# Expert blocks of 128 slots instead of 256, in a one-core decoder layer with a mixture of experts

## The edit

A block has 128 slots instead of 256, so BLOCKS becomes (8192 + 8 x 127) // 128 = 71, with 9088 slots in all (before: 39 blocks, 9984 slots). The order on TensorE becomes: up of block j, transposes of block j+1, down of block j-1. The transposed rows, the gelu's result halves and the up product's banks exist twice, by the parity of the block. The gelu's results are split in two steps of four tiles each instead of four steps of two. GpSimd gathers four blocks ahead into four buffers, and an add waits for the add before it just ahead of its own issue, where before it waited for its own landing at the end. Each up matmul streams 128 columns instead of 256; the down matmuls still stream 256, and a block has 24 of them instead of 48. Two small tiles move to other memory.

```diff
@@ -33,8 +33,8 @@
-MB = 256
-MT = MB // P
+MB = 128
+assert MB == P
 BLOCKS = (2 * N + E * (MB - 1)) // MB
...
@@ -179,8 +179,8 @@
         key = carve_2([P, B * NT, E], F32)
-        behind = carve_2([P, 2 * MT * 2 * C], F16)
-        xg = behind.rearrange("p (u i c) -> p u i c", u=2, i=MT)
+        behind = carve_2([P, 4 * 2 * C], F16)
+        xg = behind.rearrange("p (u c) -> p u c", u=4)
         carve_r2 = carver(behind)
...
@@ -191,21 +191,21 @@
         last_block = carve_r2([P, 2, E], F32)
-        before = carve_r2([1, BLOCKS, E], F32)
+        before = weights[0:1, 0, 0, E - 1, 0:2 * BLOCKS * E].bitcast(F32).rearrange("p (n e) -> p n e", e=E)
         block_f = carve_r2([1, BLOCKS], F32)
-        slot_rows = sb("slot_rows", [SLOTS // P, P, 2], F32)
-        g_token = sb("g_token", [P, 2, MT], U32)
-        g_dest = sb("g_dest", [P, MT], U32)
-        g_share = sb("g_share", [P, MT], F32)
+        slot_rows = logits[0:SLOTS // P].rearrange("p t e -> p (t e)").rearrange("p (c o) -> p c o", o=2)
+        g_token = sb("g_token", [P, 4, 1], U32)
+        g_dest = sb("g_dest", [P, 2, 1], U32)
+        g_share = sb("g_share", [P, 2, 1], F32)
         token_id = sb("token_id", [P, B * NT], F32)
...
         carve_3 = carver(work_region)
-        xgT = carve_3([P, 2 * KC, MB], F16)
-        m_gelu = carve_3([P, 2, 2, MB], F32)
-        m_hi = carve_3([P, NF, MB], F16)
-        m_lo = carve_3([P, NF, MB], F16)
-        m_y = carve_3([P, 2, MT, C], F32)
+        xgT = carve_3([P, 2, 2 * KC, MB], F16)
+        m_gelu = carve_3([P, 2, NF // 2, MB], F32)
+        m_hi = carve_3([P, 2, NF, MB], F16)
+        m_lo = carve_3([P, 2, NF, MB], F16)
+        m_y = carve_3([P, 2, C], F32)
         bdn = carve_3([P, E, C], F32)
...
@@ -504,7 +504,7 @@
-            sp.wait_ge(added, 16 * MT * BLOCKS)
+            sp.wait_ge(added, 16 * BLOCKS)
             sp.dma_start(out.rearrange("b t c -> (b t) c"), res_dram[0:N, :]).then_inc(out_stored, 16)
...
@@ -988,48 +988,51 @@
-            def block_in(j):
+            def block_in(j, u):
                 dve.wait_ge(xgT_done, at(j, 1, 1))
-                nc.vector.tensor_copy(xgT[:].rearrange("p k t -> p (k t)"), half(7)).then_inc(xgT_ready, 1)
-            def block_split(j):
-                for q in range(NF // 2):
-                    dve.wait_ge(m_gelu_ready, at(j, NF, 2 * q + 2))
-                    g = m_gelu[:, q % 2]
-                    nc.vector.tensor_copy(m_hi[:, 2 * q:2 * q + 2, :], g).then_inc(m_hi_ready, 1)
-                    dve.wait_ge(m_hi_ready, at(j, NF // 2, q + 1))
-                    nc.vector.tensor_tensor(m_lo[:, 2 * q:2 * q + 2, :], g, m_hi[:, 2 * q:2 * q + 2, :], ALU.subtract).then_inc(m_lo_ready, 1)
-            def block_out(j, u, count):
+                nc.vector.tensor_copy(xgT[:, u].rearrange("p k t -> p (k t)"), half(6 + u)[:, 0:2 * KC * MB]).then_inc(xgT_ready, 1)
+            def block_split(j, u, q):
+                dve.wait_ge(m_gelu_ready, at(j, NF, NF // 2 * (q + 1)))
+                f = slice(q * NF // 2, (q + 1) * NF // 2)
+                nc.vector.tensor_copy(m_hi[:, u, f, :], m_gelu[:, q]).then_inc(m_hi_ready, 1)
+                dve.wait_ge(m_hi_ready, at(j, 2, q + 1))
+                nc.vector.tensor_tensor(m_lo[:, u, f, :], m_gelu[:, q], m_hi[:, u, f, :], ALU.subtract).then_inc(m_lo_ready, 1)
+            def block_out(j, u, landed):
                 e = nc.vector.value_load(block_expert[0:1, bass.ds(j, 1)], min_val=0, max_val=E - 1)
-                nc.vector.tensor_copy(g_share[:], slot_share[:, bass.ds(j * MT, MT)]).then_inc(g_share_ready, 1)
+                nc.vector.tensor_copy(g_share[:, u, :], slot_share[:, bass.ds(j, 1)]).then_inc(g_share_ready, 1)
                 dve.wait_ge(m_out_done, at(j, 1, 1))
-                if count is not None:
-                    dve.wait_ge(added, 16 * MT * count)
-                nc.vector.tensor_tensor(m_y[:, u], ps[:, 4 + u, :].rearrange("p (i c) -> p i c", i=MT),
-                                        bdn[:, bass.ds(e, 1), :].to_broadcast([P, MT, C]), ALU.add).then_inc(y_sum_ready, 1)
+                if landed is not None:
+                    dve.wait_ge(added, 16 * landed)
+                nc.vector.tensor_tensor(m_y[:, u], ps[:, 4 + u, 0:C], bdn[:, bass.ds(e, 1), :].rearrange("p o c -> p (o c)"),
+                                        ALU.add).then_inc(y_sum_ready, 1)
                 dve.wait_ge(g_share_ready, at(j, 1, 1))
...
                 dve.sem_inc(passed, 1)
-                for i in range(MT):
-                    ins = nc.vector.tensor_scalar(m_y[:, u, i, :], m_y[:, u, i, :], g_share[:, i:i + 1], None, ALU.mult)
-                ins.then_inc(y_out_ready, 1)
-            block_in(0)
-            block_split(0)
+                nc.vector.tensor_scalar(m_y[:, u, :], m_y[:, u, :], g_share[:, u, 0:1], None, ALU.mult).then_inc(y_out_ready, 1)
+            def turn(j, u, first=False, last=False):
+                block_split(j, u, 0)
+                if not last:
+                    block_in(j + 1, 1 - u)
+                block_split(j, u, 1)
+                block_out(j - 1, 1 - u, None if first else j - 2)
+            block_in(0, 0)
+            block_split(0, 0, 0)
+            block_in(1, 1)
+            block_split(0, 0, 1)
             dve.wait_ge(bdn_loaded, 16)
-            def pair(it, first):
+            turn(1, 1, True)
+            turn(2, 0, True)
+            with dve.Fori(1, BLOCKS // 2 - 1) as it:
                 for u in range(2):
-                    j = it * 2 + u + 1
-                    block_in(j)
-                    block_out(j - 1, u, None if first else j - 2)
-                    block_split(j)
-            pair(0, True)
-            with dve.Fori(1, BLOCKS // 2) as it:
-                pair(it, False)
+                    turn(it * 2 + u + 1, 1 - u)
+            turn(BLOCKS - 2, 1)
+            turn(BLOCKS - 1, 0, last=True)
             block_out(BLOCKS - 1, 0, BLOCKS - 2)
...
@@ -1225,22 +1228,22 @@
-            def block_gelu(j):
+            def block_gelu(j, u, first=False):
                 e = nc.scalar.value_load(block_expert[0:1, bass.ds(j, 1)], min_val=0, max_val=E - 1)
                 for f in range(NF):
-                    q = f // 2
-                    if f % 2 == 0:
-                        sc.wait_ge(mh_done, at(j, NF // 2, q + 1))
-                    if q >= 2 and f % 2 == 0:
-                        sc.wait_ge(m_lo_ready, at(j, NF // 2, q - 1))
-                    sc.sem_inc(passed, 1)
-                    nc.scalar.activation(m_gelu[:, q % 2, f % 2, :], ps[:, q, (f % 2) * MB:(f % 2 + 1) * MB], ACT.Gelu,
+                    q, z = f // (NF // 2), f % (NF // 2)
+                    if z == 0 and not first:
+                        sc.wait_ge(m_lo_ready, at(j, 2, q - 1))
+                    if z == 0:
+                        sc.wait_ge(mh_done, at(j, 2, q + 1))
+                        sc.sem_inc(passed, 1)
+                    nc.scalar.activation(m_gelu[:, q, z, :], ps[:, 2 * u + q, z * MB:(z + 1) * MB], ACT.Gelu,
                                          bias=bup[:, bass.ds(e, 1), f:f + 1].rearrange("p o n -> p (o n)")).then_inc(m_gelu_ready, 1)
-            block_gelu(0)
+            block_gelu(0, 0, True)
             with sc.Fori(0, BLOCKS // 2) as it:
                 for u in range(2):
-                    block_gelu(it * 2 + u + 1)
+                    block_gelu(it * 2 + u + 1, 1 - u)
...
@@ -1383,38 +1386,40 @@
-            def gather(j, u):
-                nc.gpsimd.tensor_copy(g_token[:, u, :], tokens_u[:, 0, bass.ds(j * MT, MT)]).then_inc(g_token_ready, 1)
+            def gather(j, r):
+                nc.gpsimd.tensor_copy(g_token[:, r, :], tokens_u[:, 0, bass.ds(j, 1)]).then_inc(g_token_ready, 1)
                 pool.wait_ge(g_token_ready, at(j, 1, 1))
                 pool.sem_inc(passed, 1)
-                for i in range(MT):
-                    nc.gpsimd.indirect_dma_start(xg[:, u, i, :], None, xh_dram,
-                                                 bass.IndirectOffsetOnAxis(g_token[:, u, i:i + 1], 0)).then_inc(gathered[u], 16)
-            def add(j, u):
-                nc.gpsimd.tensor_copy(g_dest[:], tokens_u[:, 1, bass.ds(j * MT, MT)]).then_inc(g_dest_ready, 1)
+                nc.gpsimd.indirect_dma_start(xg[:, r, :], None, xh_dram,
+                                             bass.IndirectOffsetOnAxis(g_token[:, r, :], 0)).then_inc(gathered[r], 16)
+            def add(j, u, first=False):
+                nc.gpsimd.tensor_copy(g_dest[:, u, :], tokens_u[:, 1, bass.ds(j, 1)]).then_inc(g_dest_ready, 1)
                 pool.wait_ge(g_dest_ready, at(j, 1, 1))
                 pool.wait_ge(y_out_ready, at(j, 1, 1))
+                if not first:
+                    pool.wait_ge(added, at(j, 16, 0))
                 pool.sem_inc(passed, 1)
-                for i in range(MT):
-                    nc.gpsimd.indirect_dma_start(res_dram, bass.IndirectOffsetOnAxis(g_dest[:, i:i + 1], 0),
```

(94 more changed lines are left out.)

## The computation

```python
scores = jax.nn.sigmoid(x_flat @ gate_w.T + gate_bias)            # 4096 x 8
top_scores, top_idx = jax.lax.top_k(scores, 2)
top_scores = top_scores / (top_scores.sum(-1, keepdims=True) + 1e-06)
w = jnp.zeros((T, E), x.dtype).at[jnp.arange(T)[:, None], top_idx].add(top_scores)
h1 = jnp.einsum('th,efh->etf', x_flat, Wu) + bu[:, None, :]
a1 = jax.nn.gelu(h1, approximate=False)
y = jnp.einsum('etf,ehf->eth', a1, Wd) + bd[:, None, :]
combined = jnp.einsum('te,eth->th', w, y)
shared = (jax.nn.gelu(x_flat @ sWu.T + sbu, approximate=False) @ sWd.T + sbd) * 0.1
return (combined + shared).reshape(b, s, h)
```

## Baseline

| | |
|---|---|
| time, median of 3 runs | 1570.03 us (1567.95 to 1575.16) |
| the profiled execution | 1567.95 us, span 1566.2 us |
| PE busy | 1286.6 us (82%) |
| DVE busy | 1061.1 us (68%) |
| POOL busy | 795.8 us (51%) |
| ACT busy | 740.4 us (47%) |
| granted TensorE clock, mean over the span | 0.933 of full speed |
| MB, BLOCKS, slots in all | 256, 39, 9984 |

### One profiled run, no edit

How to read it: one execution, slowest core, us unless ns; L and a number is a source line. 1 busy time by engine, 2 the same in 40 slices (tenths; PEclk the granted TensorE clock), 3 DMA queues, 4 the chain that set the end, 5 groups by cost and what they waited for, 6 DMA issues and landing times.

```text
span 1566.2 us, 34377 instructions
## 1 busy us (share of the span) xinstructions
PE 1286.6 (82%) x10106; PEld 860.7 (55%) x10107; DVE 1061.1 (68%) x2802; ACT 740.4 (47%) x1406; POOL 795.8 (51%) x1245
## 2 busy tenths in 40 slices
PE   4777878868777777787787799887899999999993
PEld 2335335344353353353433466555788888888883
DVE  7878888788788887887894565444456565656562
ACT  4554745665556546645555466464223232323230
POOL 5454653654545536545544417765355555555551
PEclk8799898998998989989988899999899999999997
DMA  4200301103003003021030335554223232322234
GB/s 131 69 1 14 109 0 54 68 0 114 8 0 122 0 18 104 0 74 48 0 108 15 139 128 130 148 134 124 54 47 47 47 47 47 46 44 47 46 47 124
DMA packets 60628, 98.06 MB, mean 63 GB/s; under 512 B 7583, under 2 KB 51053, under 8 KB 58045
## 3 DMA queue, kind: packets, MB, share of 16 engines
q1 hardware_dynamic: 43533, 76.80, 15.4%
q0 software_dynamic: 17024, 20.53, 8.3%
HBM read 70.11 MB, written 31.60 MB: 65 GB/s over the span
## 4 chain that ended last, share of the span: by engine, by line
PE 47%; DVE 20%; issue 12%; POOL 9%; ACT 7%; DMA 4%; DVEq 1%; ACTq 0%; SPq 0%; POOLq 0%
PE ps L1776 13%; PE ps L1762 13%; PE ps L1505 4%; POOL slot_dram L1355 3%; PE ps L1550 3%; DVE ps L635 3%; DMA work_region<-in_wu 3%; PE ps L1442 2%; ACT weights_region L1119 2%; DVE work_region L635 2%; PE ps L1493 2%; PE ps L1471 2%; ACT weights_region L1089 2%; PE ps L1695 2%; POOL rstd L1255 2%
## 5 line engine op out<-in xcount | busy, mean ns | idle before, releaser
L1237 ACT ACTIVATE work_region<-ps,bup 128x256 f32<-128x256 f32 x312 | 131.0, 471 | 319.7 <-PE ps L1762 315.0
L635 DVE CUSTOM_DVE_ANT_0 ps<-ps,work_region 128x512 f32<-128x512 f32 (+3 forms) x512 | 234.3, 526 | 13.7 <-PE ps L1471 13.2
L1776 PE MATMUL ps<-weights_region,work_region 128*128 x1872 | 218.4, 273 | 5.6 <-issue 1.0
L1762 PE MATMUL ps<-work_region,weights_region 128*128 128x256 f16 x1872 | 213.0, 274 | 1.1 <-DVE work_region L993 1.1
L1089 ACT ACTIVATE weights_region<-ps 128x512 f32<-128x512 f32 (+1 forms) x256 | 167.3, 700 | 67.8 <-PE ps L1493 63.1
L1776 PEld LDWEIGHTS ps<-weights_region,work_region 128*128 128x128 f16 x1872 | 177.5, 98 | 37.7 <-issue 16.6
L1762 PEld LDWEIGHTS ps<-work_region,weights_region 128*128 x1872 | 184.2, 98 | 23.6 <-issue 1.3
L1291 POOL TENSOR_SCALAR_AFFINE_SELECT weights_region<-weights_region 128x128 f32<-128x128 f32 x512 | 135.3, 297 | 82.1 <-ACT weights_region L1089 81.7
L1401 POOL DMA_INDIRECT res_dram<-work_region,g_dest x78 | 134.7, 1726 | 81.8 <-DVE work_region L1015 63.9
L1471 PE MATMUL ps<-weights_region 128*128 128x512 f16 (+3 forms) x512 | 136.9, 357 | 31.3 <-DVE work_region L635 28.6
L1255 POOL TENSOR_TENSOR rstd<-mv,minus_half 128x1 f32<-128x1 f32 x96 | 61.4, 642 | 144.2 <-DVE mv L529 144.2
(11 more groups left out here) (155 smaller groups left out, 2373.4 us busy)
## 6 DMA issues: line engine op xcount, KB each, us to landing
work_region<-in_x SPq DMA_DIRECT2D x16, 512.0 KB, 5.4
weights_region<-in_ctx SPq DMA_DIRECT2D x8, 1024.0 KB, 5.6
weights_region<-in_ctxT SPq DMA_DIRECT2D x8, 1024.0 KB, 7.7
work_region<-in_wu SPq DMA_DIRECT2D x8, 1024.0 KB, 7.0
work_region<-in_wd SPq DMA_DIRECT2D x8, 1024.0 KB, 8.6
x_dram<-work_region SPq DMA_DIRECT2D x8, 512.0 KB, 2.9
xh_dram<-work_region SPq DMA_DIRECT2D x8, 512.0 KB, 2.9
xt_dram<-work_region SPq DMA_DIRECT2D x8, 512.0 KB, 3.9
```

The lines of the kernel that those rows point to most:

```text
L635: ins = nc.vector.tensor_tensor_reduce(ps[:, 3 + r, c:c + w], ps[:, 3 + r, c:c + w], mask[:, T - w:T], 1.0, -BIG, ALU.add, ALU.max, mx[:, ...
L1237: nc.scalar.activation(m_gelu[:, q % 2, f % 2, :], ps[:, q, (f % 2) * MB:(f % 2 + 1) * MB], ACT.Gelu, bias=bup[:, bass.ds(e, 1), f:f + 1]. ...
L1762: ins = nc.tensor.matmul(ps[:, f // 2, (f % 2) * MB:(f % 2 + 1) * MB], weights[:, 0, w, bass.ds(e, 1), c:c + P].rearrange("p o n -> p (o n)"),
L1776: ins = nc.tensor.matmul(ps[:, 4 + u, i * C:(i + 1) * C], a[:, f, i * P:(i + 1) * P], weights[:, 1, w, bass.ds(e, 1), f * C:(f + 1) * C].r ...
```

## On the chip

New time over old: 1.1146, so slower.

The kernel takes 1747.12 us (median of 5 runs, 1744.90 to 1756.35) where the kernel before takes 1570.03 (median of 5, 1564.94 to 1575.16). The ratio over all of these runs is 1.1146, with a 95% interval of 1.1118 to 1.1175; the two medians alone give 1.113. It is 177 us slower, and 220 us slower than predicted. The profiled execution is the longest of the five, 1756.35 us. It reaches the expert blocks late: its first transpose starts at 1118.4 us, in the other traces with 71 blocks at 1100.5 to 1106.0.

A forecast was written before the change was run, and what follows sets the result against it. TensorE was taken to bound the expert stage: 5.6 us a block times 71 gives 397 us, some 401 with the ends, 42 less than before; with about 3 us more saved at the ends, 1527 us was predicted, range 1512 to 1565.

The forecast's parts named there:

- The size of a block's matmuls: Expert blocks on TensorE: 4 transposes 0.22 us, 48 up matmuls 2.65, 24 down matmuls 2.62; 5.6 us a block with loads.
- The pace of the up matmuls: Up product on TensorE: 48 matmuls of 128 columns at 55 ns each, the transposes' pace, 2.65 us a block.
- The register loads: TensorE's register loads in each block: 0.1 us left for them in the 5.6 us.
- The wait for the gelu's low half: Down product before: some 0.36 us a block of waiting, mostly for gelu's last low half; should vanish with down one block behind.
- GpSimd as the next limit: GpSimd's copies, gather and add: 4.8 us a block, 5.4 from add to add; slower landing could set the period.
- The rival: Up matmuls slower than transposes through own weight load and register address; break-even 70 ns, 1672 us at 98; slower: chance 0.10.

## Looking back

### Why the prediction was wrong

**Main cause.** The kernel became slower because TensorE's instruction stream, not its array, sets the pace of the smaller blocks. Each block brings two register loads and some 54 register calculations, 48 of them addresses of the expert's weights, whether it has 128 rows or 256. Before, 39 blocks of 256 rows hid them behind matmuls of 109 ns. Now 71 blocks carry them behind less array work: a block takes 8.64 us where its matmuls need 5.52. The traces show it directly: the 32 address calculations of an up product took 4.1 us of the stream before and 4.0 after, while its matmuls went from 5.24 us to work for 2.68, and so lasted 4.1. With the addresses fixed and nothing else changed (expert 0 for all, the loads kept) the kernel took 1524.29 us instead of 1747.12, and with only the up product's addresses fixed 1570.38.

**The size of a block's matmuls: right.** The forecast was 5.6 us a block, from transposes of 55 ns, up matmuls of the same pace and down matmuls of 109. With fixed addresses for both products it was 5.53 us (5.57 on the mean of four blocks), and the up matmuls came every 56 ns. The Trainium skill, in "TensorE: Matmul & The Clock Gate", section "Wait — 56ns, not 53.3ns?", gives 55.6 ns from start to start for back-to-back matmuls of 128 columns at the full clock. The trace agrees at fixed addresses (56 ns, granted clock 1.00); with addresses from registers, at the same clock, it was 85.

**The pace of the up matmuls: the step that failed.** The 55 ns were read from the transposes and given to the up product. But the transposes read at fixed addresses, and the up product at addresses that a register gives: two calculations for each three matmuls. In the trace of the changed kernel the calculations start 0.13 us apart, with one or two matmuls between, so 32 of them hold 48 matmuls to 4.1 us: 85 ns each. Taking the 32 out of a block took 2.40 us off it. At 256 columns the same calculations, at the same distance, were covered: three matmuls lasted 327 ns, and the stream needed some 255 for them. The price could have been read before the change. The old kernel's trace has the 32 calculations of an up product starting from 1305.4 to 1309.5 us, 4.1 us, which is the pace of 85 ns that the shorter matmuls then took.

**The register loads: mis-sized.** The sum had 0.1 us a block for them. No idle time stood at the loads in the trace before, but that told only that they were hidden. Now there is 1.1 us of idle time ahead of each up product, 1.6 ahead of every fourth. With one load instead of two the block was 0.69 us shorter and the kernel took 1694.75 us. The Trainium skill, in "DMA: Bandwidth & Descriptors", section "Latency and other measured facts", has a floor of some 600 ns for a tensor_load. The traces here don't agree: a TENSOR_LOAD of TensorE lasted 0.30 us (median of 142 in the changed kernel, the shortest 0.294), and only with the test and the calculations that go with it does a load come to some 0.65 us of the stream. How much it matters depends on what else the stream has to do: with all addresses fixed, taking both loads out brought 2.5 us in the whole stage (398.4 to 395.9 us, one execution each).

**What had hidden them.** The kernel before ran the second half of its down product, 24 matmuls of 109 ns, with no calculation in between, and right behind it came the load for the up product: the stream could get ahead there. In its trace the load starts at 1304.5 us and the up product's calculations at 1305.4, 0.9 us ahead of the up product's first matmul; in the changed kernel the first matmul starts 0.1 us behind the first calculation. Two extra loads at that place cost it only 0.48 us a block of their 1.4. The change removed this stretch along with the second half of the rows.

**The wait for the gelu's low half: mis-read.** The forecast counted 0.36 us a block of waiting in the down product before, mostly for VectorE's last result, which the new order would take away. With fixed addresses, and the same waits, the old kernel's block shrank from 11.27 to 11.08 us, so half of those 0.36 us hung on the calculations too. Putting the down product one block behind did work: at fixed addresses TensorE shows no such wait.

**GpSimd as the next limit: did not come.** Its cycle was put at 4.8 to 5.4 us a block. With all addresses fixed and TensorE at 5.52 us it kept up and still waited about 1.0 us a block for VectorE, so at that pace gathering four blocks ahead and waiting only for the previous add were enough.

**The rival: right in kind, half in size.** The prediction's own strongest way to slower named exactly this, up matmuls that don't keep the transposes' pace because their place is read from a register, with break-even at 70 ns and 1672 us at 98. It came at 85 ns, which alone would give 48 x 30 = 1.4 us a block or 102 us in all, plus 1.1 to 1.6 us of idle time ahead of each up product that it did not have. It blamed the weight load as well as the register; with fixed addresses and the same weight loads the pace was 56 ns, so the address from a register, with its calculations, was the reason. Its chance of one in ten was too small: no short matmul with a register's address stood in the trace before, and the 4.1 us of its 32 calculations did.

**The ledger.** Forecast 5.6 x 71 = 397 us for the blocks, measured 8.64 x 71 = 613: 216 us more, of the 220 by which the whole kernel missed. Of the 3.1 us a block above the array's own time about 1.4 are the up matmuls' slower pace, 1.1 (every fourth block 1.6) the idle time ahead of them, and the rest are small gaps: 0.2 us around the transposes and 0.2 where the last down matmul no longer overlaps the next up product.

What stays open is why the stream needs 0.13 us from one calculation to the next when the record of one lasts 46 ns, how much of it belongs to the matmuls between, and whether fewer of them (one address for several products, or experts unrolled) would let 128-row blocks reach 1527 us with the right experts; neither was tried.

### What to carry to other kernels

Before halving a tile, count what an engine's stream does once for each tile whatever its size: register loads, address calculations, loop ends. Here it was 8.64 us of stream for 5.52 us of array, hidden in the old kernel because a block had twice the array work. Where the trace records the stream's own instructions, the time from the first to the last can be read before the change: here 4.1 us for an up product, which then took 4.1. Take the pace of a matmul from one of the same width and the same kind of address; "issue" ahead of an engine that nothing else holds up was here the sign that its stream is the limit, and fixing the addresses for one run shows how much of the time that is.

### What the runs showed of the hardware

- A matmul of 128 columns with its own weight load came every 56 ns at a fixed address and every 85 ns with two register calculations for each three matmuls, both at a granted clock of 1.00.
- A register calculation in TensorE's stream has a record of 46 ns, and 32 of them with 48 matmuls between took 4.0 us of the stream with 128 columns and 4.1 with 256. Leaving the 32 out saved 2.40 us a block, 75 ns each, where the stream was the limit; behind matmuls of 109 ns all 48 cost 0.19 us a block.
- A load into a register of TensorE lasted 0.30 us, and with its test and calculations took some 0.65 us of the stream; leaving one of two out saved 0.69 us a block where the stream was the limit, and leaving both out 0.04 us a block where all addresses were fixed.
- The end of the loop's body added some 0.5 us to the idle time ahead of the up product (1.59 instead of 1.12 us, and 0.92 instead of 0.42 with the up addresses fixed), and 0.17 us to a block (5.70 instead of 5.53) with all addresses fixed.
